# Reordering three places of a two-layer transformer kernel: the first steps and the last step of its first attention, and the head loop of its second

**Profile.** One profiled execution on the slowest core, in us unless ns is written; L12 is line 12 of the kernel. 1 busy time (PEld: TensorE's weight loads), 2 busy tenths in 40 slices (PEclk: granted clock), 3 DMA queues, 4 the chain that ended last, 5 costly groups with the idle time before them and its releaser, 6 DMA issues.

```text
span 630.3 us, 9967 instructions; the slowest of 8 cores (619.1 to 630.3 us)
## 1 busy us (share of the span) xinstructions
PE 582.1 (92%) x3318; PEld 485.4 (77%) x3318; DVE 400.1 (63%) x962; ACT 359.3 (57%) x842; POOL 299.3 (47%) x282
## 2 busy tenths in 40 slices
PE   7987889999999999999999999898999989787787
PEld 5866778888888888888888887677888867665574
DVE  3565876786886777786677666645644474356731
ACT  4354754665664566565466568636776642466731
POOL 4267776656666756775656656001544545000000
PEclk9997989999999999999999999899999999799999
DMA  7311243224242224243222400006788301633300
GB/s 224 124 44 51 53 148 85 85 84 133 69 150 84 69 85 149 68 141 93 68 71 66 150 19 18 0 1 208 249 245 241 119 2 47 173 97 95 145 1 18
DMA packets 36300, 62.63 MB, mean 99 GB/s; under 512 B 4732, under 2 KB 7676, under 8 KB 36119
## 3 DMA queue, kind: packets, MB, share of 16 engines
q1 hardware_dynamic: 36247, 61.96, 32.5%
HBM read 59.01 MB, written 2.88 MB: 98 GB/s over the span
## 4 chain that ended last, share of the span: by engine, by line
PE 74%; DVE 11%; ACT 5%; issue 5%; POOL 2%; DMA 2%; SPq 1%; DVEq 0%; ACTq 0%; POOLq 0%
PE banks L82 18%; PE banks L84 17%; PE banks L83 17%; PE banks L90 6%; PE banks L91 6%; PE banks L511 4%; PE banks L1433 2%; PE banks L1469 1%; ACT a_probs L1688 1%; DVE a_by_cos L648 1%; DVE a_attended_lo L670 1%; PE banks L1536 1%; DMA a_raw<-in_wv 1%; DVE a_by_sin L649 1%; DVE a_largest L675 1%
## 5 line engine op out<-in xcount | busy, mean ns | idle before, releaser
L786 ACT ACTIVATE a_probs<-a_probs,a_least 128x512 f32<-128x512 f32 (+3 forms) x128 | 71.5, 560 | 57.5 <-DVE a_least L631 56.2
L638 DVE TENSOR_TENSOR a_probsT_lo<-banks,a_probsT_hi 128x512 fp32r<-128x512 f32 (+3 forms) x128 | 59.4, 485 | 39.7 <-ACT a_probsT_hi L800 39.0
L800 ACT CAST a_probsT_hi<-banks 128x512 fp32r<-128x512 f32 (+3 forms) x128 | 50.9, 427 | 52.0 <-PE banks L511 51.8
L410 POOL TENSOR_TENSOR a_rotated<-a_by_cos,a_by_sin 128x512 f32<-128x512 f32 x38 | 49.1, 1293 | 65.9 <-DVE a_by_sin L650 64.6
L631 DVE CUSTOM_DVE_ANT_0 a_probs<-banks,a_causal 128x512 f32<-128x512 f32 (+2 forms) x96 | 50.6, 551 | 36.2 <-PE banks L84 35.2
L416 POOL TENSOR_TENSOR a_query_lo<-a_rotated,a_query_hi 128x512 fp32r<-128x512 f32 x32 | 41.4, 1292 | 50.8 <-ACT a_query_hi L811 50.8
L794 ACT ACTIVATE a_probs<-a_probs,a_inverse 128x128 f32<-128x128 f32 (+3 forms) x128 | 61.6, 552 | 6.7 <-DVE a_inverse L665 6.0
L82 PE MATMUL banks<-a_wo_hi,a_attended_hi 128*128 128x512 f32 x128 | 53.1, 415 | 4.3 <-DVE a_attended_lo L670 4.3
L82 PE MATMUL banks<-xT_hi,a_wq_hi 128*128 128x512 f32 x128 | 54.7, 427 | 0.1
L511 PE MATMUL banks<-ident,a_probs 128*128 128x128 f32 x320 | 52.0, 278 | 1.3 <-ACT a_probs L794 1.3
L84 PE MATMUL banks<-xT_hi,a_wq_lo 128*128 128x512 f32 x128 | 50.6, 395 | 0.0
(11 more groups left out here) (219 smaller groups left out, 1610.3 us busy)
## 6 DMA issues: line engine op xcount, KB each, us to landing
a_raw<-in_wq SPq DMA_DIRECT2D x32, 256.0 KB, 3.3
a_raw<-in_wo SPq DMA_DIRECT2D x32, 256.0 KB, 2.8
a_raw_whole<-in_gate SPq DMA_DIRECT2D x14, 256.0 KB, 2.7
a_raw_whole<-in_up SPq DMA_DIRECT2D x14, 256.0 KB, 2.8
a_raw_whole<-in_down SPq DMA_DIRECT2D x14, 256.0 KB, 2.8
f_raw<-in_gate SPq DMA_DIRECT2D x14, 256.0 KB, 4.5
f_raw<-in_up SPq DMA_DIRECT2D x14, 256.0 KB, 4.8
f_raw<-in_down SPq DMA_DIRECT2D x14, 256.0 KB, 4.2
```

What stands on the lines that cost most here:

```text
L410: nc.gpsimd.tensor_tensor(a.rotated[:], a.by_cos[:], a.by_sin[:], ALU.add).then_inc(a.rotation_added, 1)
L638: nc.vector.tensor_tensor(a.probsT[1][:, t % 2, 0:w], a.ps_turn[:, t % 2, 0:w], a.probsT[0][:, t % 2, 0:w].bitcast(F32), ALU.subtract).the ...
L786: nc.scalar.activation(tile, tile, ACT.Exp, bias=a.least[:, slot, i:i + 1], scale=-1.0, accum_out=a.total[:, slot, i:i + 1]).then_inc(a.ex ...
L800: nc.scalar.copy(a.probsT[0][:, t % 2, 0:w], a.ps_turn[:, t % 2, 0:w]).then_inc(a.turned_hi, 1)
```

**Timings so far.**

| what | before |
| --- | --- |
| time, median of 3 runs | 629.67 us (629.51 to 642.7) |
| the profiled execution | 632.07 us; its slowest core spans 630.3 us, the eight cores 619.1 to 630.3 us |
| busy on that core | PE 582.1 us (92%), DVE 400.1 us (63%), ACT 359.3 us (57%), POOL 299.3 us (47%) |
| 403 to 429 us: end of the first attention | PE busy 20.39 of 26.00 us |
| 563 to 579 us: second attention, still projecting | PE busy 12.72, ACT 9.50 of 16.00 us |
| 579 to 602 us: second attention, the rest | PE busy 18.42, DVE 15.76, ACT 15.52 of 23.00 us |

**Computes.**

```python
x = L0_attn_hidden_states                       # (2, 512, 512), float32
x = x + _L0_attn_ref(_layernorm(x), wq, wk, wv, wo)          # 32 heads of 128, 8 KV heads, rotary, causal
x = x + _L0_ffn_ref(_layernorm(x), gate_t, up_t, down_t, gate_s, up_s, down_s)   # ternary weights, 512 -> 1792 -> 512
x = x + _L1_attn_ref(_layernorm(x), w_qkv, b_qkv, w_out, b_out)   # 32 heads of 16, ALiBi, causal
x = x + _L1_ffn_ref(_layernorm(x), A, B, Wr)                 # 64 rank-16 experts, top 16

def _L0_attn_ref(h, wq, wk, wv, wo):
    q, k, v = heads(h @ wq.T), heads(h @ wk.T), heads(h @ wv.T)
    q, k = rotate(q), rotate(k)                 # by cos and sin tables
    scores = q @ repeat(k, 4).T / sqrt(128)     # some key columns scaled, then causal
    return (softmax(scores) @ repeat(v, 4)) @ wo.T

def _L1_attn_ref(x, w_qkv, b_qkv, w_out, b_out):
    q, k, v = split(x @ w_qkv.T + b_qkv)
    scores = q @ k.T / sqrt(16) + slope * position      # causal
    return softmax(scores) @ v @ w_out.T + b_out
```

**Change tried.** Three places are reordered; what is computed stays the same.

- Second attention: in each step TensorE scores head h+3 before it turns head h+1 (it was after), and VectorE masks head h+3 before it copies the turned head h+1.
- First attention, start: the low part of query 0 is taken by VectorE rather than GpSimd; GpSimd splits the first keys before the weights of query 2; TensorE interleaves the first scores with query 2 rather than query 3; and all steps of query 3's rotation move to the end of step 0 (on VectorE behind the turned tiles, on ScalarE behind the scaling of head 1, on GpSimd behind the weight pieces of step 0).
- First attention, end: the last group's output products of its first three heads are issued before the last head's attending (row tile 0) and right after it (row tile 1); the fourth head's products follow. The banks of the four row tiles are exchanged for that.

```diff
@@ -335,8 +335,9 @@
 
     def out_bank(self, g, t):
 
-        return self.ps_out[:, 0, :] if g < KV0 - 1 or t == 0 else (self.ps_out[:, 1, :], self.ps_proj[:, 0, :],
-                                                                   self.ps_proj[:, 1, :])[t - 1]
+        if g < KV0 - 1:
+            return self.ps_out[:, 0, :]
+        return (self.ps_proj[:, 0, :], self.ps_proj[:, 1, :], self.ps_out[:, 0, :], self.ps_out[:, 1, :])[t]
 
 
 def attention0_phase(nc, m, ln, a, ffn, block, arena):
@@ -417,27 +418,29 @@
 
         nc.gpsimd.memset(a.zeros[:], 0.0).then_inc(a.zeros_set, 1)
         pool.wait_ge(a.zeros_set, 1)
-        for piece in (("wv", 0), ("wv", 1), ("wk", 0), ("wq", 0), ("wq", 2)):
+        for piece in (("wv", 0), ("wv", 1), ("wk", 0), ("wq", 0)):
             split(piece)
         split_rotated(("keys", 0))
-        split_rotated(("query", 0))
+        split(("wq", 2))
         split(("wq", 3))
         add_rotation(("query", 1))
         split_rotated(("query", 1))
         split(("wq", 4))
         add_rotation(("query", 2))
         split_rotated(("query", 2))
-        add_rotation(("query", 3))
         for n in range(HEADS0):
             pieces = step_pieces(n)
             rotations = [x for x in step_projections(n) if x[0] != "values"]
-            if n + QUERIES_AHEAD - 1 < HEADS0:
+            if 0 < n and n + QUERIES_AHEAD - 1 < HEADS0:
                 split_rotated(("query", n + QUERIES_AHEAD - 1))
             split(pieces[0])
             if ("keys", n // PER_KV + 1) in rotations:
                 add_rotation(("keys", n // PER_KV + 1))
             for piece in pieces[1:]:
                 split(piece)
+            if n == 0:
+                add_rotation(("query", 3))
+                split_rotated(("query", 3))
             if ("keys", n // PER_KV + 1) in rotations:
                 split_rotated(("keys", n // PER_KV + 1))
             if n + QUERIES_AHEAD < HEADS0:
@@ -521,19 +524,21 @@
             product(nc, a.ps_out[:, 1, t * P:SEQ], [v[:, pair % 2, t, head * HD0:(head + 1) * HD0] for v in a.values],
                     [x[:, t % 2, 0:SEQ - t * P] for x in a.probsT], t == 0, t == QT - 1).then_inc(a.attend_made, 1)
 
-        def make_out(g, t):
-
-            if t == 0:
-                pe.wait_ge(a.attended_split, PER_KV * (g + 1))
-                pe.wait_ge(*a.split_of(("wo", PER_KV * g + PER_KV - 1)))
-            if g < KV0 - 1 or t == 0:
+        def make_out(g, t, heads=range(PER_KV)):
+
+            pe.wait_ge(a.attended_split, PER_KV * g + heads[-1] + 1)
+            pe.wait_ge(*a.split_of(("wo", PER_KV * g + heads[-1])))
+            if heads[0] == 0 and g < KV0 - 1:
                 wait(pe, a.out_added, QT * g + t)
-            elif t == 2:
+            elif heads[0] == 0 and t < 2:
                 pe.wait_ge(a.rotation_scaled, len(ROTATIONS))
-            for j in range(PER_KV):
+            elif heads[0] == 0 and t == 2:
+                pe.wait_ge(a.out_added, QT * g)
+            for j in heads:
                 last = product(nc, a.out_bank(g, t), [x[:, g % 2, j, t * P:(t + 1) * P] for x in a.attended],
                                [w[:, g % 2, j, :] for w in a.wo], j == 0, j == PER_KV - 1)
-            last.then_inc(a.out_made, 1)
+            if heads[-1] == PER_KV - 1:
+                last.then_inc(a.out_made, 1)
 
 
         def keep_warm(products):
@@ -565,13 +570,13 @@
         make_keys(0)
         make_query(0, range(DC))
         make_query(1, range(DC))
-        make_query(2, range(DC))
+        make_query(2, range(2))
         score(0, 0)
         score(0, 1)
-        make_query(3, range(2))
+        make_query(2, range(2, DC))
         score(0, 2)
         score(0, 3)
-        make_query(3, range(2, DC))
+        make_query(3, range(DC))
         for n in range(HEADS0):
             g, j = divmod(n, PER_KV)
             scoring, asking = n + 1 < HEADS0, n + QUERIES_AHEAD < HEADS0
@@ -592,6 +597,8 @@
                 score(n + 1, 3)
             if asking:
                 make_query(n + QUERIES_AHEAD, range(2))
+            if n == HEADS0 - 1:
+                make_out(KV0 - 1, 0, range(PER_KV - 1))
             attend(n, 0)
             turn(n, 2)
             attend(n, 1)
@@ -603,8 +610,10 @@
             attend(n, 2)
             attend(n, 3)
 
-        for t in range(3):
-            make_out(KV0 - 1, t)
+        make_out(KV0 - 1, 1, range(PER_KV - 1))
+        for t in range(2):
+            make_out(KV0 - 1, t, [PER_KV - 1])
+        make_out(KV0 - 1, 2)
         ln.turn(pe, LN_FFN0, normal[:, 0, :], ffn.ps_sum[0])
         make_out(KV0 - 1, 3)
         for t in range(1, 3):
@@ -694,6 +703,11 @@
             wait(dve, a.rotation_hi, r)
             wait(dve, a.rotation_split, r)
             nc.vector.tensor_tensor(a.rotated[:], a.by_cos[:], a.by_sin[:], ALU.add).then_inc(a.rotation_added, 1)
+
+        def split_rotated(item):
+            hi, lo = (x[:, item[1] % 4, :] for x in a.query)
+            dve.wait_ge(a.rotation_hi, ROTATION_NO[item] + 1)
+            nc.vector.tensor_tensor(lo, a.rotated[:], hi.bitcast(F32), ALU.subtract).then_inc(a.rotation_split, 1)
 
         def split_early(e):
             src, hi, lo = a.weights(EARLY_PIECES[e])
@@ -717,6 +731,7 @@
         dve.wait_ge(a.tables_q_in, 32)
         rotate(("query", 0))
         add_rotated(("query", 0))
+        split_rotated(("query", 0))
         rotate(("query", 1))
         dve.wait_ge(a.masks_in, 32)
         for place in range(QT):
@@ -742,8 +757,6 @@
                     rotate(("keys", which))
                 elif what == "values":
                     split_values(which)
-            if n == 0:
-                rotate(("query", 3))
             split_turned(n, 2)
             if scoring:
                 invert(n + 1)
@@ -754,6 +767,8 @@
                 find_largest()
             if not asking:
                 add_out(g - 1, j)
+            if n == 0:
+                rotate(("query", 3))
             if n + QUERIES_AHEAD < HEADS0:
                 rotate(("query", n + QUERIES_AHEAD))
             if n == HEADS0 - 3:
@@ -864,6 +879,8 @@
             round_turned(n, 3)
             if scoring:
                 scale_probs(n + 1)
+            if n == 0:
+                round_rotated(("query", 3))
             if ("keys", g + 1) in step_projections(n):
                 round_rotated(("keys", g + 1))
             if n == HEADS0 - 3:
@@ -1491,10 +1507,10 @@
         turn(0)
         for h in range(HEADS1):
             c, j = divmod(h, HPC)
+            if h + SCORES_AHEAD < HEADS1:
+                score(h + SCORES_AHEAD)
             if h + 1 < HEADS1:
                 turn(h + 1)
-            if h + SCORES_AHEAD < HEADS1:
-                score(h + SCORES_AHEAD)
             if h > 4 and h % 4 == ATTEND_AT:
                 attend(h // 4 - 1)
             if c + CHUNKS_AHEAD < CHUNKS1 and j == QUERY_AT:
@@ -1610,10 +1626,10 @@
             mask(h)
         for h in range(HEADS1):
             c, j = divmod(h, HPC)
+            if h + SCORES_AHEAD < HEADS1:
+                mask(h + SCORES_AHEAD)
             if h + 1 < HEADS1 and not copies_on_act(h + 1):
                 copy_turned(h + 1)
-            if h + SCORES_AHEAD < HEADS1:
-                mask(h + SCORES_AHEAD)
             if c > 0 and j == RESULT_AT - 1:
                 spread_inverse(c - 1)
             if c + CHUNKS_AHEAD < CHUNKS1 and j == QUERY_AT:
```

**Effect.** The edit saved 1.4% of the run time.

The changed kernel takes 620.91 us (median of four) against 629.67 us (median of three), a ratio of 0.9858 (95% interval 0.9832 to 0.9883): 8.9 us faster by the ratio, at a forecast of 620 us. Some executions fall into a slower state (here 648.11 us after and 642.7 us before); medians in this document are over all executions, while ratios and means over executions leave those out. The profiled execution took 619.73 us, its slowest core 617.8 us.

The account below looks back on a forecast made before the run. The prediction took a path that TensorE carries nearly throughout, so gains add: 6 us second attention, 2.1 us end and 1.8 us start of the first, together 9.9 us, from 629.7 to 620 us, between 613 and 626.

Parts of the forecast that it names:

- the ring: Second attention: score h+3 waits behind turn h+1, which needs exponential h+1; score first opens it, 2.89 to 2.4 us per two heads.
- 2 and 4: Second attention: gain of 2 us in the first half, where TensorE is fuller, and 4 us over the last 16 heads.
- two waits of TensorE: End of first attention: idle 2.16 us before the last head's attending, 1.40 us after; moved products fill them, 2.1 us gained.
- waits that go: Start of first attention: TensorE's waits of 3.83, 0.99 and 1.27 us vanish, about 6 us before costs, 1.8 us net.
- a new one behind two rotations in a row: End of step 0: rotating queries 3 and 4 back to back through one shared buffer and GpSimd holds VectorE and head 2's masks.
- the long wait behind query 3's rounding: Start of first attention: ScalarE stands 3.91 us at query 3's rounding, TensorE then waits 3.83 us; the reordering removes this.
- The named way to no gain: Late query 3 stalls steps 0 and 1 longer; in second attention keys' round trip and TensorE hold the pace; 631 us.

**Why the time came out as forecast, and which steps missed.**

**The main cause.** The largest part of the 8.9 us is the second attention, and it takes both of its reorderings at once. With the two alone the kernel took 624.22 us instead of 629.54 us (ratio 0.9908). With only the score ahead of the turn it took 630.82 us instead of 629.76 us (ratio 1.0021, no gain), with only the mask ahead of the copy 627.94 us (0.9983). Two rings ran side by side, from one exponential through the turn to the next-but-one mask: one through the score on TensorE, one through the copy on VectorE, 2.70 and 2.89 us per two heads where each was left alone. The pace before was the longer one's, 2.89 us. Cutting one leaves the other to set the pace; with both cut, two heads took 2.57 us (four in 5.13 us, on a core at full clock there).

**Second attention: size near, mechanism half right.** The forecast counted 6 us and said that the ring opens with the score ahead of the turn, as the score then needs only an earlier mask. That step failed: it left out the copy. The mask itself still stood behind a copy that waits for the turn, and with the score ahead of the turn alone two heads still took 2.89 us. That the sum survived is luck as far as the reasoning goes: the diff also had the mask ahead of the copy, to which the forecast gave no part. The stretch fell by 5.2 us in the mean of the cores. On core 5, at the same mean clock in both runs, the 32nd exponential came 6.0 us earlier after the first one (52.8 to 46.8 us), 2.5 us of it by the 17th head and 3.5 us after; the forecast had 2 and 4. Behind the last exponential the stretch grew by 0.6 us.

**End of the first attention: right in place, its return not foreseen.** The forecast counted 2.1 us from two waits of TensorE, one filled whole and one by 0.7 us. The stretch to the feed-forward fell by 2.4 us in the mean (by 1.9 us, 336.4 to 334.5, where the clock had been full before), and the first of the waits by 0.68 us (2.16 to 1.48). What the sum lacked is the next stretch: the feed-forward's first stage grew from 8.8 to 10.3 us on seven of eight cores, because TensorE's clock now falls there (0.57 over 4 us, where the lower level, 1.2 GHz, is 0.5). With the end alone changed the same happened on all eight cores (10.0 to 10.3 us), so it needs none of the other parts. The forecast put this term at nothing.

**Start of the first attention: right in direction, too small.** The forecast counted 1.8 us net, from waits that go and a new one behind two rotations in a row. The new wait came (1.50 us); the gain was 2.9 us. The mis-sized term is the long wait behind query 3's rounding: it was counted as TensorE's idle time alone. Before, all eight cores also showed a low clock between 48 and 60 us, around the end of that wait, at 1.7 us of full-speed time on five cores and 3.4 us on three; with query 3's rotation moved alone the clock at 48 to 56 us of core 5 went from 0.79 to 1.00 and the stretch fell by 2.3 us. That the fall costs time shows between cores of the kernel before: of those with no other fall in these steps, three that lost 1.7 us took 65.7 to 66.1 us, two that lost 3.4 us took 66.4 and 67.8 us. How the missed 1.1 us divides between the clock and the waits is not shown. Part of it shows up again: on half of the cores of the changed kernel the clock falls somewhat later, between 54 and 80 us, and these take 64.8 us for the stretch, the others 63.2 us.

**The sum.** Forecast 6 + 2.1 + 1.8 = 9.9 us. Measured in the stretches 5.2 + 2.4 + 2.9 = 10.5 us, less 1.3 us at the feed-forward's start and 0.4 us in the rest of it, plus 0.4 us at the very start: 9.2 us in the mean of the cores and 8.9 us by the ratio. The start, which was counted too small, and the return that was missed nearly cancel, which is luck. The parts add up about as forecast: over executions the mean span of the eight cores fell by 5.7 us with the second attention's two orders alone, by 3.0 us with the start alone and by 2.0 us with the end alone, 10.7 us together, and by 9.7 us with the whole change (614.2 us, against 623.9 us of the kernel before in the runs made beside the parts). The named way to no gain, a late query 3 that stalls for longer than the wait it removes, did not come about: with query 3's rotation moved alone the kernel was 0.5% faster.

**What stays open.** Why the clock falls at the feed-forward's start so much more often in one order of the work than in the other: the same two waits of TensorE (1.51 and 0.54 us) stand ahead of it in both. With the new end it fell there on 15 of 16 profiled cores, with the old end on none of the kernel before and on 5 of 40 in the runs that kept it; those five had also had a low clock some 20 us earlier, at 397 to 406 us, as had others that then showed none. Filling the two waits was not tried.

**What to carry to other kernels.**

Where two engines' lists both close a ring that ends at the same instruction, moving an entry in one of them can show little or nothing: before a gain is credited to a reorder, look for what stands directly ahead of the late instruction on its own engine as well as for what it waits on. A part that measures as worthless alone can be half of a pair that is worth the most; here 0 and 1.1 us (by the ratios) became 5.8 us. And a long wait of TensorE should be priced with the clock that falls around it. A wait that is filled can also bring such a fall in the next stage, as the end of the first attention did here (1.3 of its 2.4 us).

**What the runs showed of the hardware that was not expected.**

- A fall of TensorE's clock lost the same full-speed time in different places, 1.7 us (0.79 over 8 us in the first steps, 0.57 over 4 us at the feed-forward's start), but not the same time: in the changed kernel's first steps the four cores with a fall at 72 to 80 us took 64.8 us against 63.2 us on those with none, and a further fall at 54 to 60 us on two of the four added nothing. Behind the 3.8 us wait of the kernel before it fell on all eight cores. The Trainium skill (TensorE: Matmul & The Clock Gate, "What's actually happening") says that an idle TensorE goes back from 2.4 to 1.2 GHz; behind that wait the trace agrees, with 0.79 granted over 8 us.
- It also fell where only much shorter waits stood just ahead, and not alike on all cores. Ahead of the feed-forward's first products TensorE waited 1.51 and 0.54 us in both kernels: before, no core showed a slower first stage (8.8 us on all), after, seven of eight did (10.3 us), under the same program.
- Spans of the cores go with their mean granted clock: before, the core at a mean clock of 0.978 took 630.3 us, those at 0.992 took 619.1 to 621.7 us; after, those at 0.983 took 616.4 and 617.8 us, those at 0.992 610.4 to 611.9 us.
